# Ring buffers and x parts of a float32 adjacency product placed on multiples of 128 bytes in each partition

## The chip, the cores and the metric

One core of a Trainium2 chip runs the whole program. The metric is the device time of one execution in microseconds. Before the change it is 746.7 us (median of three runs, 746.68 to 746.86).

## The reference

```
def _layernorm(x, axis=-1, eps=1e-05):
    m = jnp.mean(x, axis=axis, keepdims=True)
    v = jnp.var(x, axis=axis, keepdims=True)
    return (x - m) / jnp.sqrt(v + eps)

def reference(x, adj, L0_gnn_W):      # x (8192, 128), adj (8192, 8192), W (128,), all float32
    hidden = x * W
    return _layernorm(x + adj @ hidden, axis=-1)
```

`adj` has about one non-zero in a thousand and a full diagonal, but the kernel treats it as dense: 256 MiB that have to come in from HBM.

## The kernel before

`adj` is cut into 256 tiles of 1 MiB. A tile is 128 partitions by 4 chunks by 512 rows of the result (`ROWS`): 8,192 bytes that lie together in each partition. Sixteen tiles (one group, `TPG`) make the sums of 512 result rows, so there are 16 groups. The two first groups are worked through in turns (`PAIR`, `tile_at`), because over their 32 tiles the 16 parts of `x` (256 KiB each) are loaded as well; `load_x` comes once per two tiles there.

The product is made in float32 accuracy out of TensorE's one-pass float32 form. Both factors are split in two, a rounded high part and the rest, and three of the four products are summed in PSUM:

- ScalarE writes `a_hi` from `raw` (L189, one instruction of 128x2048 per tile) and `x_hi` from `x_sb` (L178, 128x512, 16 of them).
- VectorE writes `a_lo` as `raw` less `a_hi` (L235, one instruction per tile). GpSimd writes `x_lo` (L224, 16 of them).
- TensorE makes 12 matmuls per tile: four with weights `x_hi` on `a_hi` (L314), four with `x_lo` on `a_hi` (L319), four with `x_hi` on `a_lo` (L324). The tiles of `a_hi` and `a_lo` are the operand that moves (512 columns each), the parts of x are the weights, loaded anew for each matmul.

The buffers are rings: six tiles of `raw`, three of `a_hi`, three of `a_lo`. SyncE issues every DMA. The load of tile t (L150) waits until the `a_lo` of tile t-6 is written, `a_hi` and `a_lo` of tile t wait until TensorE is done with tile t-3 (`tile_used`).

After a group ScalarE scales its sums by W into `yT` (L198), TensorE turns them with four 128x128 transposes (L336), and VectorE adds x and normalizes the rows (L241 to L284) into `o_sb`, which SyncE stores (L154). For 15 groups this work is interleaved with the tiles of the next groups; for the last one it stands at the end.

Every buffer is allocated through one small helper, `sb`, in the order in which the calls stand. Each buffer begins where the last one ended, rounded up to 32 bytes. A tile's place inside its ring adds a multiple of 8,192 bytes, a chunk's place a multiple of 2,048, a part of x a multiple of 512.

Of the kernel before, what the change touches and what calls it, by code (L numbers as in the profile page):

```python
# [5 lines left out]
F32 = mybir.dt.float32  # L6
# [4 lines left out]
P = 128  # L11
ROWS = 512
CHUNKS = 4
EPS = 1e-5


RAW = 6
# [19 lines left out]
def resnorm_program(nc, x, adj, w, ident, out):  # L37
# [9 lines left out]
    BLOCKS = ROWS // P  # L47
# [26 lines left out]
        return CHUNKS + t  # L74

    with ExitStack() as ctx:  # L76
        def sb(name, shape, dt=F32):
            return ctx.enter_context(nc.sbuf_tensor(name, shape, dt))

        def sem(name):  # L80
            return ctx.enter_context(nc.semaphore(name))

        x_sb = sb("x_sb", [P, NC, F])
        x_hi = sb("x_hi", [P, NC, F], F32R)
        x_lo = sb("x_lo", [P, NC, F], F32R)
        w_sb = sb("w_sb", [P, 1])
        ident_sb = sb("ident_sb", [P, P])
        raw = sb("raw", [P, RAW, CHUNKS, ROWS])
        a_hi = sb("a_hi", [P, HI, CHUNKS, ROWS], F32R)
        a_lo = sb("a_lo", [P, LO, CHUNKS, ROWS], F32R)  # L90
        yT = sb("yT", [P, ROWS])
        z = sb("z", [P, BLOCKS, F])
        stats = sb("stats", [P, BLOCKS, 6])
        mean = sb("mean", [P, BLOCKS])
        gap = sb("gap", [P, BLOCKS])
        within = sb("within", [P, BLOCKS])
        var = sb("var", [P, BLOCKS])
        root = sb("root", [P, BLOCKS])
        rstd0 = sb("rstd0", [P, BLOCKS])
        newton = sb("newton", [P, BLOCKS])  # L100
        rstd = sb("rstd", [P, BLOCKS])
        o_sb = sb("o_sb", [P, BLOCKS, F])

        sums = ctx.enter_context(nc.psum_tensor("sums", [P, BANKS, ROWS], F32))
        turned = ctx.enter_context(nc.psum_tensor("turned", [P, BLOCKS, F], F32))
# [122 lines left out]
        def _(vec):  # L228
# [18 lines left out]
            def variance(g):  # L247
                done = g * VEC_STEPS
                for b in range(BLOCKS // 2, BLOCKS):
# [8 lines left out]
                vec.tensor_tensor(gap[:, :], gap[:, :], gap[:, :], ALU.mult).then_inc(vec_step, 1)  # L258
                vec.tensor_scalar(within[:, :], within[:, :], 1.0 / F, EPS, ALU.mult, ALU.add)\
                   .then_inc(vec_step, 1)  # L260
# [109 lines left out]
```

## Time and profile before

| what | value |
|---|---|
| median of the runs | 746.7 us |
| profiled execution, its own time | 746.91 us |
| its span | 745.1 us |
| TensorE busy | 730.1 us, 98% |
| VectorE busy | 643.7 us, 86% |
| ScalarE busy | 512.7 us, 69% |
| mean rate of the DMA engines | 372 GB/s |

The profiled execution lies 0.2 us above the median, and 1.8 us of its time lie outside the span. TensorE's busy time is modelled in its ends, since matmuls are pipelined; the distance from start to start is the safer number.

### The profile page before, as it was taken

The numbers are of one execution on the slowest core, as the hardware profiler recorded it, in microseconds if no ns is written. First come the engines' busy times: TensorE is split into PE (matmuls) and PEld (weight loads), VectorE is DVE, ScalarE is ACT, GpSimd is POOL, SyncE is SP. The second block draws the span as 40 slices with busy tenths as digits, with TensorE's granted clock in tenths as the row PEclk, the third lists the DMA queues.
The fourth block names the chain that finished last, engine by engine and source line by source line (L and its number), as shares of the span: only waits on it lengthen the run. The fifth ranks groups of instructions, "written<-read, shape, count | busy, mean of one in ns | idle before, by whom it ended". The sixth has DMA issues, their size and how long they took to land.

```text
span 745.1 us, 8081 instructions
## 1 busy us (share of the span) xinstructions
PE 730.1 (98%) x3136; PEld 583.1 (78%) x3136; DVE 643.7 (86%) x579; ACT 512.7 (69%) x309; POOL 45.9 (6%) x20
## 2 busy tenths in 40 slices
PE   6999999999999999999999999999999999999995
PEld 4777778888888888888888888888888888888884
DVE  3888889998897988989898898988979889898985
ACT  5777877676766667676676766767666676766762
POOL 2555410000000000000000000000000000000000
PEclk9999999999999999999999999999999999999999
DMA  8999999999999999999999999999999999999970
GB/s 325 419 416 417 418 420 421 419 381 382 388 350 405 348 405 387 343 411 353 395 364 372 398 343 415 364 385 365 365 413 357 383 367 369 413 349 390 368 294 15
DMA packets 42374, 277.42 MB, mean 372 GB/s; under 512 B 4832, under 2 KB 5216, under 8 KB 9696
## 3 DMA queue, kind: packets, MB, share of 16 engines
q1 hardware_dynamic: 42336, 276.91, 95.6%
q8 instruction: 24, 0.39, 0.2%
q14 instruction: 14, 0.11, 0.0%
HBM read 272.70 MB, written 4.19 MB: 372 GB/s over the span
## 4 chain that ended last, share of the span: by engine, by line
PE 88%; DMA 8%; DVE 2%; ACT 1%; SPq 0%; issue 0%; DVEq 0%; ACTq 0%
PE sums L324 29%; PE sums L319 29%; PE sums L314 29%; DMA raw<-adj_l 8%; DVE a_lo L235 1%; ACT a_hi L189 1%; PE turned L336 1%; SPq L148 0%; DVE o_sb L284 0%; DVE z L241 0%; ACT yT L198 0%; DVE stats L245 0%; DVE stats L250 0%; SPq L140 0%; DVEq L76 0%
## 5 line engine op out<-in xcount | busy, mean ns | idle before, releaser
L235 DVE TENSOR_TENSOR a_lo<-raw,a_hi 128x2048 fp32r<-128x2048 f32 (+1 forms) x259 | 586.3, 2276 | 89.7 <-ACT a_hi L189 88.9
L189 ACT ACTIVATE a_hi<-raw 128x2048 fp32r<-128x2048 f32 (+1 forms) x259 | 491.5, 1898 | 189.2 <-PE sums L324 164.7
L314 PE MATMUL sums<-a_hi,x_hi 128*128 128x512 f32 x1024 | 284.2, 399 | 6.9 <-ACT a_hi L189 6.7
L324 PE MATMUL sums<-a_lo,x_hi 128*128 128x512 f32 x1024 | 281.9, 397 | 0.4 <-DVE a_lo L235 0.2
L319 PE MATMUL sums<-a_hi,x_lo 128*128 128x512 f32 x1024 | 280.9, 396 | 0.0
L314 PEld LDWEIGHTS sums<-a_hi,x_hi 128*128 128x128 f32 x1024 | 191.7, 188 | 54.2 <-issue 5.8
L324 PEld LDWEIGHTS sums<-a_lo,x_hi 128*128 128x128 f32 x1024 | 191.5, 188 | 50.4 <-DVE a_lo L235 4.4
L319 PEld LDWEIGHTS sums<-a_hi,x_lo 128*128 128x128 f32 x1024 | 192.7, 188 | 47.2
L224 POOL TENSOR_TENSOR x_lo<-x_sb,x_hi 128x512 fp32r<-128x512 f32 x16 | 45.7, 2857 | 50.6 <-ACT x_hi L178 50.6
L198 ACT ACTIVATE yT<-sums,w_sb 128x512 f32<-128x512 f32 x16 | 11.0, 686 | 17.9 <-PE sums L324 17.9
L284 DVE TENSOR_SCALAR o_sb<-z,mean,rstd 128x128 f32<-128x128 f32 x64 | 17.8, 341 | 0.0
L203 ACT ACTIVATE root<-var 128x4 f32<-128x4 f32 x16 | 3.3, 206 | 19.2 <-DVE var L262 19.2
L241 DVE TENSOR_TENSOR z<-turned,x_sb 128x512 f32<-128x512 f32 x16 | 11.0, 684 | 5.5 <-PE turned L336 5.5
L178 ACT ACTIVATE x_hi<-x_sb 128x512 fp32r<-128x512 f32 x16 | 9.8, 614 | 1.3 <-DMA x_sb<-x_l 1.3
L336 PEld LDWEIGHTS turned<-ident_sb,yT 128*128 128x128 f32 x64 | 7.9, 140 | 3.2 <-ACT yT L198 1.2
L336 PE MATMUL turned<-ident_sb,yT 128*128 128x128 f32 x64 | 9.6, 273 | 0.8 <-ACT yT L198 0.8
L245 DVE BATCH_NORM_STATS2 stats<-z 128x6 f32<-128x128 f32 x32 | 7.8, 286 | 0.6
L250 DVE BATCH_NORM_STATS2 stats<-z 128x6 f32<-128x128 f32 x32 | 7.7, 282 | 0.0
L257 DVE TENSOR_SCALAR mean<-mean 128x4 f32<-128x4 f32 x16 | 2.7, 171 | 0.6
L253 DVE TENSOR_TENSOR mean<-stats 128x4 f32<-128x4 f32 x16 | 2.7, 166 | 0.6
L262 DVE SCALAR_TENSOR_TENSOR var<-gap,within 128x4 f32<-128x4 f32 x16 | 2.6, 164 | 0.5
L271 DVE SCALAR_TENSOR_TENSOR newton<-rstd 128x4 f32<-128x4 f32 x16 | 2.6, 162 | 0.5
(13 smaller groups left out, 19.9 us busy)
## 6 DMA issues: line engine op xcount, KB each, us to landing
raw<-adj_l SPq DMA_DIRECT2D x255, 1024.0 KB, 7.5
x_sb<-x_l SPq DMA_DIRECT2D x16, 256.0 KB, 12.9
out_l<-o_sb SPq DMA_DIRECT2D x15, 256.0 KB, 7.9
raw<-adj_l SPq DMA_DIRECT2D x4, 256.0 KB, 4.6
out_l<-o_sb SPq DMA_DIRECT2D x2, 128.0 KB, 1.7
ident_sb<-ident_l SPq DMA_DIRECT2D x1, 64.0 KB, 7.6
w_sb<-w_l SPq DMA_DIRECT2D x1, 0.5 KB, 6.6
```

Source lines behind the costliest of these rows:

```text
L178: act.activation(x_hi[:, cs], x_sb[:, cs], ACT.Copy).then_inc(x_hi_made, 1)
L189: act.activation(a_hi[:, t % HI, chunks], raw[:, t % RAW, chunks], ACT.Copy)\
L198: act.activation(yT[:, :], sums[:, g % BANKS], ACT.Copy, scale=w_sb[:, 0:1])\
L224: pool.tensor_tensor(x_lo[:, cs], x_sb[:, cs], x_hi[:, cs].bitcast(F32), ALU.subtract).then_inc(x_lo_made, 1)
L235: vec.tensor_tensor(a_lo[:, t % LO, chunks], raw[:, t % RAW, chunks], a_hi[:, t % HI, chunks].bitcast(F32), ALU.subtract).then_inc(lo_made, 1)
L241: vec.tensor_tensor(z[:, :, :], turned[:, :, :], x_sb[:, g * BLOCKS:(g + 1) * BLOCKS], ALU.add).then_inc(vec_step, 1)
L245: vec.bn_stats(stats[:, b], z[:, b]).then_inc(vec_step, 1)
L284: vec.tensor_scalar(o_sb[:, b], z[:, b], mean[:, b:b + 1], rstd[:, b:b + 1], ALU.subtract, ALU.mult).then_inc(rows_made, 1)
L314: pe.matmul(sums[:, bank], x_hi[:, k * CHUNKS + c], a_hi[:, t % HI, c], start=(k == 0 and c == 0), stop=False)
L319: pe.matmul(sums[:, bank], x_lo[:, k * CHUNKS + c], a_hi[:, t % HI, c], start=False, stop=False)
L324: mm = pe.matmul(sums[:, bank], x_hi[:, k * CHUNKS + c], a_lo[:, t % LO, c], start=False, stop=(k == TPG - 1 and c == CHUNKS - 1))
L336: mm = pe.transpose(turned[:, b], yT[:, b * P:(b + 1) * P], ident_sb[:, :])
```

## The change

No instruction is added, removed or moved: each engine has the same instructions in the same order, and only line numbers shift by three. What changes is where buffers lie. The helper `sb` now rounds a buffer's start up to 128 bytes in each partition (`LINE`) unless 32 is asked for, and the small tensors are allocated last.

```
+LINE = 128
...
-        def sb(name, shape, dt=F32):
-            return ctx.enter_context(nc.sbuf_tensor(name, shape, dt))
+        def sb(name, shape, dt=F32, align=LINE):
+            return ctx.enter_context(nc.sbuf_tensor(name, shape, dt, align_bytes=align))
...
         x_lo = sb("x_lo", [P, NC, F], F32R)
-        w_sb = sb("w_sb", [P, 1])
-        ident_sb = sb("ident_sb", [P, P])
         raw = sb("raw", [P, RAW, CHUNKS, ROWS])
         a_hi = sb("a_hi", [P, HI, CHUNKS, ROWS], F32R)
         a_lo = sb("a_lo", [P, LO, CHUNKS, ROWS], F32R)
         yT = sb("yT", [P, ROWS])
         z = sb("z", [P, BLOCKS, F])
-        stats = sb("stats", [P, BLOCKS, 6])
-        mean = sb("mean", [P, BLOCKS])
...
-        rstd = sb("rstd", [P, BLOCKS])
         o_sb = sb("o_sb", [P, BLOCKS, F])
+        ident_sb = sb("ident_sb", [P, P])
+        w_sb = sb("w_sb", [P, 1], align=32)
+        stats = sb("stats", [P, BLOCKS, 6], align=32)
...
+        rstd = sb("rstd", [P, BLOCKS], align=32)
```

The start of each buffer within a partition, in bytes, as both programs place them, and what is left over a multiple of 128 and of 256:

| buffer | before | over 128, 256 | after | over 128, 256 |
|---|---|---|---|---|
| `x_sb` | 16512 | 0, 128 | 16512 | 0, 128 |
| `x_hi` | 49280 | 0, 128 | 49280 | 0, 128 |
| `x_lo` | 82048 | 0, 128 | 82048 | 0, 128 |
| `raw` | 115360 | 32, 160 | 114816 | 0, 128 |
| `a_hi` | 164512 | 32, 160 | 163968 | 0, 128 |
| `a_lo` | 189088 | 32, 160 | 188544 | 0, 128 |
| `yT` | 213664 | 32, 160 | 213120 | 0, 128 |
| `z` | 215712 | 32, 160 | 215168 | 0, 128 |
| `o_sb` | 218112 | 0, 0 | 217216 | 0, 128 |

The parts of x keep their places. `raw`, `a_hi`, `a_lo`, `yT` and `z` all move down by 544 bytes, so their distances from one another stay as they are.

## Rows read from the trace of the kernel before

**Rows 1.** The page: busy time, its slices, and the chain by line.
```profile
PE 730.1 (98%) x3136; PEld 583.1 (78%) x3136; DVE 643.7 (86%) x579; ACT 512.7 (69%) x309; POOL 45.9 (6%) x20
...
PEclk9999999999999999999999999999999999999999
...
PE sums L324 29%; PE sums L319 29%; PE sums L314 29%; DMA raw<-adj_l 8%; DVE a_lo L235 1%; ACT a_hi L189 1%; PE turned L336 1%; SPq L148 0%; DVE o_sb L284 0%; DVE z L241 0%; ACT yT L198 0%; DVE stats L245 0%; DVE stats L250 0%; SPq L140 0%; DVEq L76 0%
```

**Rows 2.** Windows: busy us (count) by engine, PEclk, DMA share, GB/s.
```profile
19.00:56.00 37.00, 36.89 (x156) 28.57 (x157) 30.87 (x13) 28.28 (x21) 19.97 (x7) 1.00 1.02 417
...
335.00:410.00 75.00, 75.00 (x327) 60.37 (x326) 67.63 (x67) 51.59 (x30) 0.00 (x0) 1.00 0.98 371
```

**Rows 3.** The chain in order of time, first 84 us: start, us, what.
```profile
9.99 15.87 DMA raw<-adj_l
...
30.45 12.59 DMA raw<-adj_l
43.04 0.02 issue
...
43.12 1.93 ACT a_hi L189
...
45.14 2.47 DVE a_lo L235
...
47.62 12.37 DMA raw<-adj_l
...
64.57 12.84 DMA raw<-adj_l
...
82.31 1.20 PE sums L324 x4
```

**Rows 4.** Waits of TensorE's weight loads on VectorE: 19:56, 56:93, 93:130.
```profile
PEld sums L324 <- DVE a_lo L235: 2.2, 7, 0.5
...
PEld sums L324 <- DVE a_lo L235: 1.9, 5, 0.7
...
PEld sums L324 <- DVE a_lo L235: 0.3, 1, 0.3
```

**Rows 5.** Timeline of TensorE, amid loads (304) and after the last load (728).
```profile
304.43 1.09 PE L314 MATMUL sums<-a_hi,x_hi 128*128 128x512 f32 x4
...
307.23 1.09 PE L314 MATMUL sums<-a_hi,x_hi 128*128 128x512 f32 x4
...
728.30 1.09 PE L314 MATMUL sums<-a_hi,x_hi 128*128 128x512 f32 x4
...
731.10 1.09 PE L314 MATMUL sums<-a_hi,x_hi 128*128 128x512 f32 x4
```

**Rows 6.** Timeline of TensorE in its first tile: start us, us, what.
```profile
9.89 1.91 PE L319 MATMUL sums<-a_hi,x_lo 128*128 128x512 f32 x4
11.59 1.91 PE L324 MATMUL sums<-a_lo,x_hi 128*128 128x512 f32 x4
```

**Rows 7.** DMA, 20 to 80 us: GB/s by slice, total.
```profile
GB/s 399 421 437 426 400 419 415 431 393 431 415 410 416 419 426 397 430 434 399 414 422 431 410 414 416 421 419 411 437 410 396 419 419 437 397 431 406 426 403 421
DMA packets 4618, 25.02 MB, mean 417 GB/s; under 512 B 511, under 2 KB 511, under 8 KB 1918
```

**Rows 8.** Timeline of ScalarE while raw tiles alone are loaded.
```profile
94.43 1.92 ACT L189 ACTIVATE a_hi<-raw 128x2048 fp32r<-128x2048 f32 x1 [0.68 <-DMA raw<-adj_l]
...
106.84 1.92 ACT L189 ACTIVATE a_hi<-raw 128x2048 fp32r<-128x2048 f32 x1 [0.56 <-DMA raw<-adj_l]
```

**Rows 9.** ScalarE's lines by source: duration ns min/median/max.
```profile
L189 ACT ACTIVATE a_hi<-raw x6: 629/632/1918, 5.1 to 14.6; 128x512 fp32r<-128x512 f32 x4, 128x2048 fp32r<-128x2048 f32 x2
...
L178 ACT ACTIVATE x_hi<-x_sb x16: 608/612/629, 3.5 to 93.1; 128x512 fp32r<-128x512 f32 x16
```

**Rows 10.** Weight loads by source, and VectorE's a_lo.
```profile
L319 PEld LDWEIGHTS sums<-a_hi,x_lo x1024: 187/187/333, 9.5 to 735.3; 128*128 128x128 f32 x171
...
L235 DVE TENSOR_TENSOR a_lo<-raw,a_hi x259: 691/2292/2745, 5.8 to 730.5; 128x2048 fp32r<-128x2048 f32 x128, 128x512 fp32r<-128x512 f32 x2
```

More of the change, by code:

```diff
@@ L92, in resnorm_program @@
         z = sb("z", [P, BLOCKS, F])
-        stats = sb("stats", [P, BLOCKS, 6])
-        mean = sb("mean", [P, BLOCKS])
[L95 to L100, printed above, removed]
-        rstd = sb("rstd", [P, BLOCKS])
-        o_sb = sb("o_sb", [P, BLOCKS, F])
+        o_sb = sb("o_sb", [P, BLOCKS, F])
+        ident_sb = sb("ident_sb", [P, P])
+        w_sb = sb("w_sb", [P, 1], align=32)
+        stats = sb("stats", [P, BLOCKS, 6], align=32)
+        mean = sb("mean", [P, BLOCKS], align=32)
+        gap = sb("gap", [P, BLOCKS], align=32)
+        within = sb("within", [P, BLOCKS], align=32)
+        var = sb("var", [P, BLOCKS], align=32)
+        root = sb("root", [P, BLOCKS], align=32)
+        rstd0 = sb("rstd0", [P, BLOCKS], align=32)
+        newton = sb("newton", [P, BLOCKS], align=32)
+        rstd = sb("rstd", [P, BLOCKS], align=32)
         sums = ctx.enter_context(nc.psum_tensor("sums", [P, BANKS, ROWS], F32))
```

## The prediction

> **What bounds the kernel now.** I read the page first. TensorE is busy for 730.1 of 745.1 us, its granted clock stands at nine tenths or more in every slice (1.00 in the windows, the upper of its two levels, 2.4 GHz), and the chain that ended last runs through its three matmul lines for 29% each. A DMA of `raw` holds 8% of it [rows 1, 2]. So there are two limits, and the next views say where each one counts.
>
> The windows show it by stretch. From 335 to 410 us TensorE is busy all 75.00 us, with the DMA engines at 371 GB/s. From 19 to 56 us it is busy for 36.89 of 37.00 us, with the DMA engines at 417 GB/s, as fast as they run anywhere [rows 2]. The chain in order of time puts the border at 82 us. Until then it goes around a loop: a load of a raw tile (12.4 to 12.8 us from issue to landing), `a_hi`, `a_lo`, and the load that this `a_lo` sets free. From 82.31 us it stays on TensorE [rows 3]. One turn of the loop takes 47.62 - 30.45 = 17.17 us, the next one 64.57 - 47.62 = 16.95 us. In one turn six tiles and three parts of x arrive, 6 x 1.049 + 3 x 0.262 = 7.08 MB, and at the 417 GB/s of this stretch [rows 7] that is 17.0 us. So the loop turns at the pace at which bytes arrive.
>
> TensorE's own pace is read from start to start. A tile of 12 matmuls takes 307.23 - 304.43 = 2.80 us while loads run, and 731.10 - 728.30 = 2.80 us when none runs any more [rows 5]. That is 233.3 ns per matmul of 512 columns. Six tiles take 16.8 us, so in the first 82 us the DMA is slower than TensorE by only 0.15 to 0.37 us per six tiles. TensorE's waits there are small: 2.2 + 1.9 + 0.3 = 4.4 us from 19 to 130 us [rows 4], and none of this kind later.
>
> The whole: 256 tiles x 2.80 = 716.8 us of matmuls in a span of 745.1 us. The 28.3 us that are left are the head, the waits just named, the transposes and the last group's epilogue. 96% of the time is thus one number, the 233.3 ns.
>
> **The change part by part.** Every instruction keeps its place in its queue. I price five kinds of access to the buffers that move by 544 bytes, from 32 bytes past a multiple of 128 onto one.
>
> *TensorE reads the moving operand* `a_hi` and `a_lo`, 3072 times. Before, all of these reads begin 32 bytes past a multiple of 128, so no row of this trace shows an aligned one beside a shifted one. Bounds: 512 columns at 2.4 GHz are 213.3 ns, and the trace shows that the array can take a column per cycle. In the first tile four matmuls go by in 11.59 - 9.89 = 1.70 us, 425 ns each [rows 6]. That is 512 columns at 1.2 GHz (426.7 ns), the lower level, with nothing on top, and from the same shifted addresses. At the upper level 20.0 ns lie on top. Lower end of the saving: 0. Upper end: 3072 x 20.0 = 61.4 us. I take 0. A matmul pays the same 233.3 ns with and without DMA traffic, and at the lower clock the shifted start costs nothing. What the 20 ns are the trace does not say; weight loading, which also happens for each matmul (187 ns of record in a 233 ns distance [rows 10]), is as near an explanation as a read that can't keep up, and its addresses don't change.
>
> *ScalarE and VectorE* read `raw` and write `a_hi` and `a_lo`. Here a row compares the two placements: ScalarE's 128x512 copy takes 632 ns on shifted buffers, 612 ns on those of x that lie on multiples of 128 already, though the first one of x took 629 ns too [rows 9]. So the saving is between 0 and 20 ns per instruction. It lies off the path from 82 us on (VectorE is busy 67.63 of 75.00 us, ScalarE 51.59 [rows 2]). Before that it is in the loop once per six tiles and engine: about four turns x 2 x 0.02 = 0.16 us at most, of which I take 0. If the cover were gone (TensorE faster), VectorE's 2.29 us per tile [rows 10] would come next, far under 2.80.
>
> *DMA writes into* `raw`, 8,192 bytes per partition. From 82 us on, TensorE covers them. Before, they set the pace, so a gain of a share f is worth about (82.3 - 10.0) x f. The nearest rows do not show shifted writes to be poor. While raw tiles come alone, five of them take 106.84 - 94.43 = 12.41 us [rows 8], 2.48 us and 422 GB/s each. While x comes too, the mean is 417 GB/s [rows 7]: two tiles and a part are 2.36 MB, 5.66 us; less 4.96 us for the tiles, the part takes 0.69 us, or 378 GB/s, with an aligned target. Its packets are a quarter as long, so this is no clean comparison, but it gives no hint of a cost of 32 bytes. Upper end of the gain: the best slice in this stretch, 437 GB/s [rows 7], is 4.8% above the mean, and 72.3 x 0.048 = 3.5 us. That is less than TensorE's 4.4 us of waits, so all of it would count. Lower end: 0. I take 0, nearest to the pair of rates.
>
> The Trainium skill (DMA: Bandwidth & Descriptors, How a descriptor splits into AXI transactions) says that transactions are counted from multiples of 256 bytes. A start 160 past such a multiple pays five extra beats of 32 bytes, a start 128 past it pays four. By that the packet of 8,192 bytes goes from 261 to 260 beats, 0.4%, and the sum would be 0.3 us lower: multiples of 128 would be the wrong target. No row here shows it.
>
> *Transposes, `z`, `o_sb`*: they are covered except for the last group's epilogue. There four transposes read `yT`, a dozen VectorE instructions and two stores follow; at up to 20 ns apiece (the difference in [rows 9]) that is under 0.4 us, of either sign, since `o_sb` lay on a multiple of 256 and now lies 128 past one. I take 0.
>
> *The weights* don't move, but their place against the moving operand does; see the last rival.
>
> Sum against the profiled execution's 746.9 us: 0 from each. Against the median of 746.7 us I say 746.6.
>
> **The rivals.** A difference of 0.2%, 1.5 us, is about what a measurement of this kernel can tell from no change.
>
> *The transfers get faster.* For it: the first 82 us hang on bytes, and the gap to TensorE's pace is narrow. Against it: the pair of rates above. It would take 1.5 / 72.3, 2.1% more rate, to be seen. Half of the upper end, 1.8 us, gives 744.9; the upper end 743.2. Chance 0.15.
>
> *TensorE gets faster.* The 20 ns over 512 columns are then the price of reads that begin in the middle of a line. If such a line were 64 bytes, a row of 2,048 bytes would touch 33 instead of 32, and 233.3 / 33 = 7.1 ns would go, 21.7 us in all: 725.0 us. If all 20 ns go, TensorE's 61.4 us give 685.3 us. The DMA would allow it: 256 tiles x 2.48 us are 635 us, besides x, head and tail. For it: the unexplained 20 ns at the upper clock only. Against it: 1.70 us for four matmuls at the lower clock from the same addresses, where no part of a line is wasted. Chance 0.11.
> The Trainium skill (TensorE: Matmul & The Clock Gate, Back-to-back issue gap) puts such a gap at N/2.4 + 2.5 ns, 216 ns for 512 columns. This trace disagrees with 233.3 ns; by that rule, if alignment were what is missing, the time would be 746.7 - 3072 x 17.5 ns, an estimate of 693 us.
>
> *Slower: weight loads and moving reads collide.* Before, `x_hi` and `x_lo` began on multiples of 128 and the moving operand 32 bytes off. Now both begin on such multiples, and each matmul starts beside the load of the next weights. If they touch the same part of the memory in step, one waits. The trace has one case of two readers that cost each other something: VectorE's `a_lo` takes 2.47 us in the chain while GpSimd still works on x, against 2.29 us otherwise [rows 3, 10], 8% more. 8% on a weight load of 187 ns is 15 ns, and up to 233.3 - 187 = 46 ns are free: no effect. 8% on the moving read would be 18.7 ns x 3072 = 57 us, 804 us. It decides from 0.5 ns per matmul (1.5 us). Against it: weights walk through parts at 512-byte steps, so nothing held them apart for long before. Chance 0.05. The same sign would come from transfers that get slower on the new places by over 2.1%: 748.2 us and up, chance 0.05, since nothing in the rows asks for it.
>
> **How the numbers follow.** No change holds 0.61, with its own range of 745.6 to 747.6 us. The two faster cases hold 0.15 and 0.11, the slower ones 0.10, and 0.03 are for a small shift past the bound of either sign. So faster 0.27, same 0.61, slower 0.12. The range takes in the transfers' upper end, 743.2, and on the other side 748.4, a slowdown of the transfers by a little over their 2.1%. It leaves out TensorE's gain (0.11), its collision (0.05) and a little more, under 0.2.
>
> **What the changed profile would show.** Right: matmuls of a tile still 2.80 us apart in the middle and after the last load; the loop in the first 82 us still 17 us per turn at 417 GB/s; waits of TensorE's weight loads on `a_lo` near 4.4 us; ScalarE's copy within 20 ns of 1.92 us. Transfers faster: over 425 GB/s from 20 to 80 us, and the chain on TensorE well before 82 us. TensorE faster: under 2.78 us per tile. Collision: over 2.80 us per tile, or weight loads of more than 187 ns. My forecast is wrong above all if the 20 ns per matmul are in the reads: nothing else in this kernel repeats 3072 times on the path.

## The result

The changed kernel takes 729.6 us (median of four runs, 729.30 to 730.17) against 746.8 us before, a ratio of 0.977 with a 95% interval of 0.9753 to 0.9787. The forecast was no change, 746.6 us, with a range down to 743.2. It was wrong.

The page of the changed kernel: busy time, granted clock, GB/s in 40 slices, chain by line. It answers [rows 1]; line numbers are three higher.

```profile
PE 712.1 (98%) x3136; PEld 583.2 (80%) x3136; DVE 641.8 (88%) x579; ACT 513.1 (71%) x309; POOL 45.9 (6%) x20
...
PEclk9999999999999999999999999999999999999998
...
GB/s 326 418 418 415 418 420 422 422 408 392 404 367 404 376 388 408 358 424 360 389 405 358 422 358 407 384 378 421 345 422 362 398 412 347 428 353 403 400 297 15
...
PE sums L327 28%; PE sums L317 28%; PE sums L322 28%; DMA raw<-adj_l 10%; DVE a_lo L238 2%; ACT a_hi L192 1%; PE turned L339 1%; SPq L151 0%; DVE o_sb L287 0%; DVE z L244 0%; ACT yT L201 0%; DVE stats L248 0%; DVE stats L253 0%; SPq L143 0%; DVEq L79 0%
```

TensorE lost 18.0 us of busy time and stayed at 98% of the span. The other engines kept theirs within 2 us. Where the time went is seen in the timeline of TensorE, which answers [rows 5]: amid loads (304 us) and after the last one (713 us).

```profile
304.13 1.07 PE L317 MATMUL sums<-a_hi,x_hi 128*128 128x512 f32 x4
...
306.85 1.07 PE L317 MATMUL sums<-a_hi,x_hi 128*128 128x512 f32 x4
...
713.77 1.07 PE L317 MATMUL sums<-a_hi,x_hi 128*128 128x512 f32 x4
...
716.49 1.07 PE L317 MATMUL sums<-a_hi,x_hi 128*128 128x512 f32 x4
```

A tile takes 2.72 us in place of 2.80, or 226.7 ns per matmul in place of 233.3. The slow first tile shows nothing of it (it answers [rows 6]): 11.66 - 9.95 = 1.71 us for four matmuls, 1.70 before. The profile's granted clock reads 1.00 for this stretch in both traces. That it is the lower level is read from the pace alone: 427 ns are 512 columns at 1.2 GHz, and the spacing falls to about 230 ns at 15 us before the change and at 14 us after it.

```profile
9.95 1.91 PE L322 MATMUL sums<-a_hi,x_lo 128*128 128x512 f32 x4
...
11.66 1.91 PE L327 MATMUL sums<-a_lo,x_hi 128*128 128x512 f32 x4
```

256 tiles x 0.08 us would be 20.5 us, and the span is 17.4 us shorter. The rest was lost in the stretch where bytes set the pace. Here is the chain of the changed kernel in order of time, to be held against [rows 3]:

```profile
30.45 12.70 DMA raw<-adj_l
...
47.73 12.37 DMA raw<-adj_l
...
64.67 12.38 DMA raw<-adj_l
...
81.92 12.10 DMA raw<-adj_l
```

The loop turns in 17.28, 16.94 and 17.25 us, about as before, but six tiles now cost TensorE 16.3 us. So TensorE waits on the bytes for one turn more: the chain settles on it at 98.89 us, not 82.31. In the kernel before, 638 us lay between 98.89 us and the end of TensorE's last matmul (736.86 us). Less some 6 us for transposes that is 226 tiles, and 226 x 0.08 = 18.1 us, close to the 17.4 measured. Seen the other way, TensorE's waits for `a_lo` grew from 4.4 us of its weight loads [rows 4] and 0.2 of its matmuls to 6.2 + 0.9 = 7.1 us:

```profile
PEld sums L327 <- DVE a_lo L238: 6.2, 15, 0.6
...
PE sums L327 <- DVE a_lo L238: 0.9, 5, 0.2
```

20.5 us less the 2.5 us by which the waits grew are 18.0 us.

The DMA moved the same 417 GB/s from 20 to 80 us as before [rows 7].

### The profile page after: what moved, and what is told of

Its sections match the earlier page's. It is cut to its first block, busy times and chain, and to the rows that moved or that the text cites. A ratio compares the mean times of both kernels' runs of the same rounds, so it can differ in the third digit from the quotient of the medians.

```text
span 727.7 us, 8081 instructions
## 1 busy us (share of the span) xinstructions
PE 712.1 (98%) x3136; PEld 583.2 (80%) x3136; DVE 641.8 (88%) x579; ACT 513.1 (71%) x309; POOL 45.9 (6%) x20
## 4 chain that ended last, share of the span: by engine, by line
PE 85%; DMA 10%; DVE 2%; ACT 2%; issue 0%; SPq 0%; DVEq 0%; ACTq 0%
PE sums L327 28%; PE sums L317 28%; PE sums L322 28%; DMA raw<-adj_l 10%; DVE a_lo L238 2%; ACT a_hi L192 1%; PE turned L339 1%; SPq L151 0%; DVE o_sb L287 0%; DVE z L244 0%; ACT yT L201 0%; DVE stats L248 0%; DVE stats L253 0%; SPq L143 0%; DVEq L79 0%
## 5 line engine op out<-in xcount | busy, mean ns | idle before, releaser
L317 PE MATMUL sums<-a_hi,x_hi 128*128 128x512 f32 x1024 | 277.9, 393 | 7.0 <-ACT a_hi L192 6.9
L327 PE MATMUL sums<-a_lo,x_hi 128*128 128x512 f32 x1024 | 276.5, 392 | 0.9 <-DVE a_lo L238 0.9
L322 PE MATMUL sums<-a_hi,x_lo 128*128 128x512 f32 x1024 | 274.7, 390 | 0.0
L279 DVE SCALAR_TENSOR_TENSOR rstd<-newton,rstd 128x4 f32<-128x4 f32 x16 | 2.6, 163 | 0.6
```

Of the source, the lines that this page charges most:

```text
L317: pe.matmul(sums[:, bank], x_hi[:, k * CHUNKS + c], a_hi[:, t % HI, c], start=(k == 0 and c == 0), stop=False)
L322: pe.matmul(sums[:, bank], x_lo[:, k * CHUNKS + c], a_hi[:, t % HI, c], start=False, stop=False)
L327: mm = pe.matmul(sums[:, bank], x_hi[:, k * CHUNKS + c], a_lo[:, t % LO, c], start=False, stop=(k == TPG - 1 and c == CHUNKS - 1))
```

## Experiments

All kernels have the instructions of the changed one, but for the data type in the two bf16 kernels; they differ in where buffers begin. `past` puts a pad of so many bytes ahead of a buffer:

```
+        def sb(name, shape, dt=F32, align=LINE, past=0):
+            if past:
+                ctx.enter_context(nc.sbuf_tensor(name + "_pad", [P, past // 4], F32, align_bytes=32))
+                align = 32
```

In the first four kernels `LINE` stays at 128: a padded buffer starts 32 bytes past a multiple of 128, and the ones behind it are pushed on by 128 bytes or more. In the later ones that use `past`, `LINE` is 32 (16 in g_d16), and a pad moves what follows by its own size.

The matmul spacings below are means over 165 to 188 groups of four between 200 and 700 us, from the start of a group to the start of the next one, a quarter of it, by the records' starts in ns. Groups next to a transpose are left out. The distance is the start of the moving operand (`a_hi` or `a_lo`) less the start of the weights (`x_hi` or `x_lo`). I give it modulo 512 bytes, the step from one weight tile to the next. Times with no ratio beside them in the text are of one execution each. The columns name the products: hi·hi (`x_hi` on `a_hi`), lo·hi (`x_lo` on `a_hi`), hi·lo (`x_hi` on `a_lo`).

| kernel | distances hi·hi, lo·hi, hi·lo | ns per matmul, same order | us |
|---|---|---|---|
| before | 32, 32, 32 | 233.3, 233.3, 233.4 | 746.8 |
| changed | 0, 0, 0 | 226.7, 226.8, 226.7 | 729.6 |
| e1_a32 | 32, 32, 160 | 233.0, 233.3, 235.3 | 748.5 |
| e2_raw32 | 128, 128, 128 | 233.4, 233.3, 233.3 | 747.0 |
| e3_x32_a32 | 256, 128, 384 | 232.0, 233.5, 231.7 | 744.5 |
| e5_x32 | 224, 96, 224 | 233.3, 233.3, 233.3 | 747.0 |
| f1_line256 | 0, 0, 0 | 226.7, 226.8, 226.8 | 728.1 |
| f2_all32 | 0, 0, 0 | 226.7, 226.8, 226.7 | 729.8 |
| f3_d64_d256 | 64, 64, 256 | 233.6, 228.1, 229.9 | 739.4 |
| f4_d512_d1024 | 0, 0, 0 | 226.7, 226.8, 226.7 | 729.4 |
| g_d16 | 16, 16, 16 | 227.5, 227.5, 227.4 | 731.7 |
| g_d64 | 64, 64, 64 | 229.6, 228.1, 229.0 | 735.5 |
| g_d128 | 128, 128, 128 | 233.3, 233.3, 233.3 | 746.8 |
| g_d256 | 256, 256, 256 | 226.7, 226.8, 226.7 | 729.3 |
| g_d480 | 480, 480, 480 | 233.3, 233.3, 233.4 | 746.8 |
| k_xlo128 | 256, 128, 256 | 228.1, 234.0, 227.7 | 736.5 |

### First: which buffer, and does its own start decide?

Four kernels put one group of buffers back to 32 bytes past a multiple of 128: `a_hi` and `a_lo`; `raw`; the weights and the moving operand; the weights.

```
-        a_hi = sb("a_hi", [P, HI, CHUNKS, ROWS], F32R)
-        a_lo = sb("a_lo", [P, LO, CHUNKS, ROWS], F32R)
+        a_hi = sb("a_hi", [P, HI, CHUNKS, ROWS], F32R, past=32)
+        a_lo = sb("a_lo", [P, LO, CHUNKS, ROWS], F32R, past=32)
```

> The changed kernel with a_hi and a_lo alone put back to 32 bytes past a multiple of 128; raw, yT, z and x stay on multiples. Theory A (where the moving operand of a matmul starts decides): 2.80 us per tile as before the change, and about 746.6 us. Theory B (where the transfers into raw land decides): 2.72 us per tile, 729.6 us. Theory C (the distance between the start of the weights and that of the moving operand decides, 32 bytes apart again): 2.80 us, as A.

Measured: 748.5 us, ratio 1.0025 (1.0016 to 1.0035). `raw` lay on its multiple of 128 and the gain was gone, so theory B falls: transfers alone are not the cause. The pads put `a_lo` not 32 but 160 bytes off `x_hi`, and the hi·lo matmuls are the slowest of all, at 235.3 ns; so this kernel is a little slower than the one before the change.

> The changed kernel with raw alone put back to 32 bytes past a multiple of 128. A and C: 2.72 us per tile and 729.6 us, within 0.2%. B: 2.80 us and 746.6 us. It also prices 32 bytes for the DMA writes by themselves: if they cost nothing, 417 GB/s from 20 to 80 us, as in both kernels.

Measured: 747.0 us, ratio 1.0002 (0.9993 to 1.0012). That is what B expected, and B had just fallen with e1_a32. `a_hi` and `a_lo` lie on multiples of 128 here, against A. But the pad also moved them, by 128 bytes with the rounding, so that they are out of step with the weights. The timeline shows that the matmuls themselves are slow, 502.76 - 499.96 = 2.80 us:

```profile
499.96 1.10 PE L325 MATMUL sums<-a_hi,x_lo 128*128 128x512 f32 x4
...
502.76 1.10 PE L325 MATMUL sums<-a_hi,x_lo 128*128 128x512 f32 x4
```

> x_hi, x_lo, a_hi and a_lo all begin 32 bytes past a multiple of 128, so weights and moving operand are no longer apart, but both are shifted. A: 2.80 us per tile, 746.6 us. C: 2.72 us per tile, 729.6 us.

Measured: 744.5 us, ratio 0.9969 (0.9958 to 0.9981). This was badly built for its purpose. A 32-byte pad ahead of each of four buffers, rounded to 128, put `x_lo` 128 bytes out of step with `x_hi`, and `a_lo` with `a_hi`. So it doesn't have the equal distances that its expectation speaks of.

> x_hi and x_lo alone begin 32 bytes past a multiple of 128; a_hi and a_lo stay on one. A: 2.72 us per tile, 729.6 us, since the weight loads have some 39 ns of room per matmul (187 of 226.7 ns). C: 2.80 us, 746.6 us.

Measured: 747.0 us, ratio 1.0003 (0.9994 to 1.0013). With the weights off their multiples of 128 and the moving operand still on multiples of 128, the whole gain is lost. The rounding moved more than the weights, `x_lo` by 160 bytes and the rings by 256, so this is no clean shift of 32 bytes. Still, a start of the moving operand on a multiple of 128 is not enough (A falls). What the slow ones share is that weights and moving operand are out of step by something other than zero. The next four test that.

### Second: the distance, all else apart

> Every large buffer on a multiple of 256 bytes (LINE = 256), so that x_hi, x_lo, a_hi and a_lo all begin 256 bytes past a multiple of 8,192; in the changed kernel all four begin 128 bytes past one. Theory C2, formed after the first four runs (the distance of the moving operand's start from the weights' start, taken modulo some size of at least 256, decides; zero is fast): 2.72 us per tile, 729.6 us. Theory A2 (only the one absolute start 128 is fast): 2.80 us, 746.7 us.

```
-LINE = 128
+LINE = 256
```

Measured: 728.1 us, ratio 0.9751 (0.9735 to 0.9767), 2.72 us per tile.

> x_hi and all that is allocated after it moved 32 bytes on: x_hi, x_lo, raw, a_hi and a_lo all begin 160 bytes past a multiple of 8,192, no one of them on a multiple of 64 or 128, and all distances as in the changed kernel. C2: 2.72 us per tile, 729.6 us. A (the absolute start of the moving operand) and A2: 2.80 us, 746.7 us.

```
-        x_hi = sb("x_hi", [P, NC, F], F32R)
+        x_hi = sb("x_hi", [P, NC, F], F32R, past=32)
```

(with `LINE = 32`, so that what follows keeps its distances). Measured: 729.8 us, ratio 0.9772 (0.9757 to 0.9786). Its timeline: 503.10 - 500.38 = 2.72 us.

```profile
500.38 1.07 PE L325 MATMUL sums<-a_hi,x_lo 128*128 128x512 f32 x4
...
503.10 1.07 PE L325 MATMUL sums<-a_hi,x_lo 128*128 128x512 f32 x4
```

This run decides. Weights, rings and `raw` all begin 32 bytes past a multiple of 128, where the rings and `raw` stood before the change, and the kernel is as fast as the changed one. Not where a buffer starts but how weights and moving operand stand to each other sets the matmul's pace. Nor is it how the rings stand to `raw`: before the change they were in step with it and slow, in m_raw256 (below) they are 128 bytes out of step with it and fast.

> x_hi, x_lo at 128, a_hi at 192 and a_lo at 384 past a multiple of 8,192: distances 64 for the matmuls on a_hi and 256 for those on a_lo. C2 with a period of 256 bytes: the matmuls on a_lo stay at 226.7 ns, those on a_hi go to 233.3 ns, 2.77 us per tile. C2 with a period of 512 or more: all at about 233 ns, 2.80 us. With a period of 64 all stay at 226.7 ns, but the earlier run with raw shifted, where this distance was 128, speaks against that.

```
+        a_hi = sb("a_hi", [P, HI, CHUNKS, ROWS], F32R, past=64)
+        a_lo = sb("a_lo", [P, LO, CHUNKS, ROWS], F32R, past=192)
```

Measured: 739.4 us. No period explains it neatly. The same distance 64 costs the hi·hi matmuls 6.9 ns and the lo·hi ones 1.3 ns, and the ones at 256 pay 3.2 ns. With distances mixed, a group seems to feel its neighbours as well.

> x_hi, x_lo at 128, a_hi at 640 and a_lo at 1152 past a multiple of 8,192: distances 512 and 1024. Weights walk in steps of 512 bytes and the moving operand in steps of 2,048, so C2 with a period of up to 512: everything stays at 226.7 ns, 2.72 us per tile. With a longer period: about 233 ns for those on a_hi, or for all.

```
+        a_hi = sb("a_hi", [P, HI, CHUNKS, ROWS], F32R, past=512)
+        a_lo = sb("a_lo", [P, LO, CHUNKS, ROWS], F32R, past=512)
```

Measured: 729.4 us. Distances of 512 and 1024 bytes are as good as none, so it is not being close together that helps.

### Third: one distance for all matmuls

The four kernels have a pad of 64, 256, 480 or 16 bytes ahead of `a_hi` alone; `a_lo` follows in step.

> a_hi and a_lo both start 64 bytes past the start of the weights, modulo 512 (192 against 128 past a multiple of 8,192). Measured so far by that distance: 0 gives 226.7 ns per matmul, 32 and 128 give 233.3 ns. Theory C2 (the distance decides) with a smooth course: between them, 2.72 to 2.80 us per tile, 730 to 747 us. Theory P (only a distance of a whole 512 bytes is fast): 2.80 us, 747 us.

Measured: 735.5 us, between.

> As the run before, with a distance of 256 bytes. If the period is 256: 2.72 us per tile and 729.6 us. If it is 512: 2.80 us and 747 us. In the run with distances 64 and 256 mixed, the matmuls on a_lo (256) stood between, at 230.0 ns, so something between, 738 us, would not surprise.

Measured: 729.3 us, all three kinds at 226.6 to 226.9 ns. So 256 bytes count as no distance.

> As before, with 480 bytes, which is 32 bytes short of 512, the mirror of the placement before the change. If the sign of the distance does not matter: 2.80 us and 747 us. If the weight load is harmed only by a moving read that runs ahead of it: 2.72 us per tile, or less, and 729.6 us or less.

Measured: 746.8 us. 480 is 32 short of 512 and as slow as 32: at 32 bytes the sign doesn't matter.

> As before, with 16 bytes (x_sb, x_hi and x_lo begin 112 past a multiple of 8,192, a_hi and a_lo 128 past it). P: 2.80 us, 747 us. If the unit of what collides is 32 or 64 bytes, 16 bytes may still count as the same place: 2.72 us, 729.6 us.

Measured: 731.7 us, between, closer to the fast end.

### Fourth: what was left open

> a_hi and a_lo start 128 bytes past the start of the weights modulo 8,192, raw and the weights as in the changed kernel. Distances of 0, 256, 512 and 1024 are fast, 32 and 480 slow, 64 and 16 between. Theory C2 with a period of 256: slow, 2.80 us per tile, 747 us. With a period of 128: 2.72 us, 729.6 us, and it was the 32 bytes of raw that made the earlier run slow.

```
+        a_hi = sb("a_hi", [P, HI, CHUNKS, ROWS], F32R, past=128)
```

Measured: 746.8 us. With everything on a multiple of 128, exactly as the change intends, but `a_hi` and `a_lo` 128 bytes out of step, all of the gain is gone. The smallest distance found to be as good as none is 256. The records of single weight loads don't tell the placements apart: their median is 188 ns here as in the changed kernel, so the cost shows in the spacing alone. Timeline, 502.96 - 500.16 = 2.80 us:

```profile
500.16 1.10 PE L325 MATMUL sums<-a_hi,x_lo 128*128 128x512 f32 x4
...
502.96 1.10 PE L325 MATMUL sums<-a_hi,x_lo 128*128 128x512 f32 x4
```

> x_hi, a_hi and a_lo agree modulo 256, x_lo alone lies 128 bytes off. If each matmul is priced by the distance between its own weights and its own moving operand: the matmuls with x_lo at 233.3 ns, the others at 226.7 ns, 2.75 us per tile and 736 us. If one buffer out of step spoils its neighbours too: all near 233 ns, 747 us.

```
+        x_lo = sb("x_lo", [P, NC, F], F32R, past=128)
...
+        a_hi = sb("a_hi", [P, HI, CHUNKS, ROWS], F32R, past=128)
```

Measured: 736.5 us, and the timeline of one tile shows the cost where the odd buffer is used: the `x_lo` group (L325) lasts 502.34 - 501.41 = 0.93 us, those before and after it 0.92 and 0.91.

```profile
500.49 1.08 PE L320 MATMUL sums<-a_hi,x_hi 128*128 128x512 f32 x4
501.41 1.10 PE L325 MATMUL sums<-a_hi,x_lo 128*128 128x512 f32 x4
502.34 1.07 PE L330 MATMUL sums<-a_lo,x_hi 128*128 128x512 f32 x4
503.25 1.08 PE L320 MATMUL sums<-a_hi,x_hi 128*128 128x512 f32 x4
```

By the means it is 234.0 ns against 228.1 and 227.7. So the neighbours pay 1.0 to 1.4 ns too, and the starts of single matmuls show which. Of the four hi·hi matmuls the first three take 227 ns each and the last one 233; the four lo·hi ones take 240, 232, 231 and 232, the four hi·lo ones 231, 227, 227 and 227 ns. The cost begins one matmul ahead of the first with `x_lo`, where its weights can be loaded while `a_hi` still moves, and it ends one matmul after the last.

> All four split parts in bfloat16 in place of the rounded float32, so that the products are of bf16 parts; placed as in the changed kernel, all four at 128 past a multiple of 2,048. The moving operand is now 1,024 bytes per matmul and partition. If the 13.4 ns above 213.3 ns that remain come from the rate of the reads or from the 4-byte weight load: about 215 ns per matmul. If they are TensorE's own: 226.7 ns. The time itself then hangs on the DMA (2.48 us per tile), 680 us or more.

```
-F32R = mybir.dt.float32r
+F32R = mybir.dt.bfloat16
```

Measured: 701.5 us, with every matmul at 215.8 ns. The products are of bfloat16 parts, so this is no version of the kernel; it measures the matmul's pace at 2 bytes per element.

> The bf16 kernel with a_hi and a_lo 32 bytes further on. If two reads of 4 bytes per column are needed for the collision: no difference from the bf16 kernel before it. If the distance alone does it: some ns more per matmul, 6.7 at most by what float32 paid.

Measured: 701.4 us and 215.8 ns again. Timeline, 404.50 - 403.63 = 0.87 us for four:

```profile
403.63 1.03 PE L320 MATMUL sums<-a_hi,x_hi 128*128 128x512 bf16 x4
404.50 1.03 PE L325 MATMUL sums<-a_hi,x_lo 128*128 128x512 bf16 x4
```

The weight loads of the three bf16 groups have a median of 98 ns in the record, against 188 ns in the changed kernel and 187 before [rows 10]. So a distance of 32 bytes is felt with 4-byte operands and not with 2-byte ones; other distances were not tried in bf16.

```profile
L325 PEld LDWEIGHTS sums<-a_hi,x_lo 128*128 128x128 bf16 x1024 | 100.4, 98 | 121.2 <-issue 0.8
```

### Last: the transfers

> The changed kernel with raw on a multiple of 256 bytes and a_hi and a_lo 256 bytes further on than in the changed kernel (384 past a multiple of 8,192), a distance already measured as fast; x stays. If the writes into raw gain from multiples of 256: 424 GB/s from 20 to 80 us, the chain on TensorE much before 98 us, and some 1.5 us less than the changed kernel, 728.1 us. If it was x_sb or chance: 417 GB/s and 729.6 us.

```
+        raw = sb("raw", [P, RAW, CHUNKS, ROWS], past=128)
+        a_hi = sb("a_hi", [P, HI, CHUNKS, ROWS], F32R, past=128)
```

Measured: 728.0 us (727.60 to 728.14), ratio 0.9746 (0.9733 to 0.9759).

> The changed kernel itself once more (the same addresses and instructions), beside the run before on the same chip: 729.6 us, 417 GB/s from 20 to 80 us, 2.72 us per tile.

Measured: 729.5 us (729.12 to 729.72), ratio 0.9768 (0.9754 to 0.9781). The DMA view from 20 to 80 us of the kernel with `raw` on a multiple of 256, then that of the changed kernel beside it:

```profile
DMA packets 4680, 25.43 MB, mean 424 GB/s; under 512 B 522, under 2 KB 522, under 8 KB 1930
```

```profile
DMA packets 4619, 25.01 MB, mean 417 GB/s; under 512 B 512, under 2 KB 512, under 8 KB 1920
```

And the chain of the former in its first 100 us:

```profile
7.30 12.69 DMA raw<-adj_l
...
24.66 1.20 PE sums L330 x4
...
47.08 11.91 DMA raw<-adj_l
...
63.65 12.46 DMA raw<-adj_l
...
81.05 1.20 PE sums L330 x4
```

With `raw` on a multiple of 256 bytes the rate is 1.7% higher. The chain is on TensorE from 24.66 to 42.5 us, goes back to the loads for two turns, and settles on TensorE at 81.05 us in place of 98.71. The two kernels are 1.5 us apart (0.2%), with no run of one inside the spread of the other on the same chip, though the two intervals overlap. f1_line256 (728.1 us, also 424 GB/s) had the same gain over f2_all32 (729.8 us, 417 GB/s) beside it. k_xlo128 has `raw` on a multiple of 256 too and `x_sb` where it was, and its rate is 424 GB/s as well, with slower matmuls; all kernels with `raw` elsewhere show 417 or 418. So it is the place of `raw`. f1_line256 and m_raw256 both beat the changed kernel, by 1.5 us.

## Why the prediction was wrong

**What bounds the kernel** was right. 96% of the time was the one number, 233.3 ns, and the first stretch hung on bytes.

**"TensorE reads the moving operand: I take 0"** is the step that failed. The bounds were sound (0 to 61.4 us) and the 20 ns on top of 512 columns were named as the only unexplained term on the path. Measured were 6.6 ns of them (233.3 to 226.7), 3072 x 6.6 = 20.3 us, of which 17.4 us reached the span. Two arguments led me to zero. The first, that a shifted start costs nothing at the lower clock, is true in both traces, if the pace there is the lower clock, and proves little: at 1.2 GHz the same reads need half the rate. The second, that weight loading is as near an explanation and its addresses don't change, was half right. The addresses of the weights are part of it, but what counts is their place against the moving operand, and that did change.

**The rival "TensorE gets faster"** had the right sign and the wrong mechanism. It blamed reads that begin in the middle of a line, which f2_all32 refutes. Its first price, 7.1 ns and 21.7 us, comes near the measured 6.6 ns and 20.3 us by accident.

**The rival "weight loads and moving reads collide"** named the pair of accesses that matters, and had the sign backwards. It took the placement before as the one that keeps them apart. The runs show that being in step (0 or 256 bytes) is the good case, and 32, 128 or 480 bytes the bad one. Nor does any median of the weight loads rise above 188 ns, the sign that it named. Its argument that weights walk in steps of 512 bytes, "so nothing held them apart for long", overlooked that 512 is a multiple of 256: the steps leave the distance as it is.

**Transfers** were right at zero for this change: 417 GB/s in both. The Trainium skill (DMA: Bandwidth & Descriptors, How a descriptor splits into AXI transactions) was cited for 256 as the boundary that counts. It words this for what a transaction reads; carried over to the writes into `raw`, the estimate by its beats goes from 260 to 256, 1.6%, for a start moved from 128 past such a multiple onto one. The runs agree: the rate rose by 1.7%. From 160 to 128 past it the estimate is one beat, 0.4%, and no difference showed.

**ScalarE, VectorE** at zero were right. VectorE's `a_lo` has a median of 2292 ns in both kernels.

**The gap between matmuls.** The Trainium skill (TensorE: Matmul & The Clock Gate, Back-to-back issue gap) puts it at N/2.4 + 2.5 ns, 216 ns for 512 columns. The bf16 kernels agree at 215.8 ns, the float32 ones do not, at 226.7 to 235.3. The section means this for a single isolated matmul, and has about 131 ns for 512 columns in a stream of weight loads and matmuls, which is what this kernel is; no run here comes near that, so the measurement decides. The same page (Step-by-step: what each phase is for) holds that loading the next weights takes no SBUF read bandwidth from the running matmul. For bf16 the two runs fit it; for 4-byte operands the measurement decides: the pace of a matmul hangs on where the weights lie against the moving operand, 226.7 or 233.3 ns.

**What stays open.** No run shows what in the memory the two reads share; that they collide is inferred from the distance, not seen. The remaining 226.7 - 215.8 = 10.9 ns per matmul in step go away with 2-byte operands, but why is not shown: they may be the 4-byte weight load or the same conflict at its smallest, and no distance tried gave less. Why mixed distances spoil a neighbour (f3_d64_d256) and why 16 and 64 lie between is open too. e3_x32_a32 has hi·hi at a distance of 256 and still pays 232.0 ns, which the rule from the uniform runs alone doesn't give.

## What to carry to other kernels

Where TensorE is the bound with 4-byte operands (float32r here), place the stationary and the moving buffers so that they begin at the same residue modulo 256 bytes, all of them, and read the spacing of matmuls from start to start in a stretch without stalls to see whether it worked; bf16 operands did not care about 32 bytes. Where DMA writes set the pace, put their targets on multiples of 256, not 128; here that was worth 1.7% of the rate for rows of 8,192 bytes. And when one number makes up 96% of the time and is above its arithmetic floor, give a change that touches its operands more than a token chance.

## What the hardware showed that was not expected

- The spacing of 128x128x512 float32 matmuls ran from 226.7 to 235.3 ns by nothing but relative buffer placement, 3.8%, at a granted clock of 1.00; bf16 was 215.8 ns in both placements tried.
- With every buffer on a multiple of 128 and nothing wrong but 128 bytes between weights and moving operand, the kernel took 746.8 us (g_d128) against 729.3 with 256 bytes (g_d256).
- From 20 to 80 us, with DMA writes of 8,192 bytes per partition into `raw`, the rate was 417 GB/s on starts 160 and 128 bytes past a multiple of 256 alike, and 424 GB/s on multiples of 256.
